# Layer 1's attention by eight heads at once, with the maximum subtracted ahead of the transposes

### Which function is being tuned?

```python
# layer 1, for one core: s = 256 tokens, 16 heads, dk = 8
q = (q_in @ Wq + bq).reshape(256, 16, 8); k, v alike from k_in
scores = einsum('qhd,khd->hqk', q, k) / sqrt(8)
scores = where(mask == 0, -1e9, scores)
attn = softmax(scores, axis=-1)
ctx = einsum('hqk,khd->qhd', attn, v).reshape(256, 128)
return ctx @ Wo + bo
# the block
x1 = layer_norm(tgt + mha(tgt, tgt), ln1)          # self-attention
x2 = layer_norm(x1 + mha(x1, memory), ln2)         # cross-attention
out = layer_norm(x2 + relu(x2 @ W1 + b1) @ W2 + b2, ln3)
# then the layer's mixture: a shared expert and 4 of 16 routed ones
```

### What does the change do?

A run of 16 heads is now two octets. Scores of eight heads go to four banks: four heads at a time, each on 32 rows, with float32 keys of which only one head in each group of 32 features is kept (km, made once for each attention by VectorE and ScalarE, or by GpSimd). All queries of a tile are used as they are. For each quad of four heads VectorE scales, masks and reduces as before; then the maximum is subtracted in SBUF, by GpSimd for three heads and by VectorE for the fourth. TensorE transposes these centred scores, and ScalarE takes the exponential on its way from PSUM, 512 columns at a time. The splits into bfloat16 parts, the trips through DRAM, the selected queries and the copies of the transposed weights go. The order of the steps (TURNS) is new, and some banks of the feed-forward block are others. In the diff the old bodies of the functions, shown above, are left out.

```diff
+OCTETS = 2
+AT_SCORES, AT_MAX, AT_WEIGHTS, AT_VALUES, AT_RESULT = (0, 2), (0, 1, 2, 3), (1, 3, 4, 5), (4, 6), (5, 7)
...
+UNIT_STEPS = AT_RESULT[1] + 1
...
-            + [("bias0", b, None)] + mix[4:7] + [("mask", b, None)] + mix[7:]
-            + [("back", b, "m0")] + norm(b, "X") + [("busy", b, 8), ("turn", b, None), ("k", b, 1), ("q", b, 1), ("v", b, 1),
-               ("split", b, "k"), ("split", 1, "q"), ("base", b, "sa")])
+            + [("bias0", b, None)] + mix[4:7] + [("mask", b, None), ("km", b, 2)] + mix[7:]
+            + [("back", b, "m0")] + norm(b, "X") + [("busy", b, 8), ("turn", b, None), ("k", b, 1), ("q", 0, 1), ("km", b, 1), ("v", b, 1),
+               ("q", 1, 1), ("v_aug", b, 1), ("base", b, "sa")])
 
 
...
-TURNS = [
-    10, 2, 2, 2, 1, 1, 2, 1, 1, 2, 1, 1, 1, 3, 1, 1, 1, 1, 2, 1, 1, 2, 1, 1, 1, 1, 1, 2, 4, 1, 1, 2, 2, 1, 2, 1, 1,
-    1, 1, 2, 2, 2, 2, 2, 3, 1, 2, 1, 1, 1, 1, 1, 2, 1, 2, 1, 1, 1, 5, 1, 1, 3, 2, 1, 1, 2, 1, 1, 1, 2, 1, 2, 2, 2,
-    1, 9, 1, 8,
-]
+TURNS = [5, 1, 2, 1, 1, 1, 1, 1, 1, 1, 1, 2, 2, 3, 1, 1, 1, 1, 1, 1, 1, 1, 2, 1, 1, 1, 3, 1, 4, 1, 4, 1, 3, 1, 4, 1, 3, 1, 3, 1, 1, 2, 3, 1, 1, 3, 1, 2, 1, 1, 2, 1, 1, 4, 1, 13, 1, 8]
...
+        k2_nat, km = sb("k2_nat", [P, SEQ]), sb("km", [P, 2, QUADS, SEQ])
+        q_l1 = sb("q_l1", [P, TILES, P])
...
-        sc_s, p_s = soft[:, 0:3, :], soft[:, 3:6, :]
+        sc_s = soft[:, :, :].rearrange("p k (j t) -> p (k j) t", j=2)
...
-        SCORE_BANKS, TURN_BANKS = (R[0], H[1]), R[1:3]
-        OWN_BANKS = ((R[0], H[1]), (H[0], Y))
+        SCORE_BANKS, TURN_BANKS = (R[0], H[0], H[1], Y), R[1:3]
...
+        def head_at(c, o, half):
+            return QUADS * c + 2 * o + half
+        def soft_slot(h, k):
+            return (4 * h + k) % 12
+        def top_slot(h, k):
+            return (4 * h + k) % HEADS
 
...
-            def save_q(run):
...
-            def split(n, full, parts, res, high, rest, mid, done):
...
+            def masked_keys():
+                g.wait_ge(k2_ready, 1)
+                for j in range(QUADS):
+                    t.done(g.tensor_scalar(km[:, 1, j, :], k2_nat[:, :], col[:, COL_ROW + j:COL_ROW + j + 1], None, ALU.mult), km_pool)
+            def unit(u, m0):
+                if u not in AT_MAX:
+                    return
+                h = 2 * m0 + AT_MAX.index(u)
+                for k in range(3):
+                    x = sc_s[:, soft_slot(h, k), :]
+                    g.wait_ge(scored, 4 * h + k + 1)
+                    t.done(g.tensor_scalar(x, x, nmax[:, top_slot(h, k):top_slot(h, k) + 1], None, ALU.subtract), centred)
...
+            def unit(u, m0):
+                if u in AT_VALUES:
+                    o = m0 + AT_VALUES.index(u)
+                    act.wait_ge(pv, o + 1)
+                    if o >= 2:
+                        act.wait_ge(o_turned, o - 1)
+                    t.done(act.activation(o_s[:, o % 2, :], O[:, 0:SEQ], ACT.Copy), o_saved)
+                if u in AT_WEIGHTS:
+                    h = 2 * m0 + AT_WEIGHTS.index(u)
+                    if h >= 4:
+                        act.wait_ge(pv, h // 2 - 1)
+                    for e in range(2):
+                        act.wait_ge(ptT, 2 * h + e + 1)
+                        t.done(act.activation(pT[:, (2 * h + e) % 8, :], TURN_BANKS[e][:, :], ACT.Exp, scale=-1.0), weights)
+            def queries(n, b, a):
+                act.wait_ge(q_proj, n + 1)
+                t.done(act.activation(q_l1[:, b, :], M[:, 0:P], ACT.Identity, bias=col[:, COL_BQ + a:COL_BQ + a + 1]), q_ready)
 
...
+                if kind == "km" and arg == 1:
+                    act.wait_ge(km_dve, 2)
+                    for j in (2, 3):
+                        t.done(act.activation(km[:, 0, j, :], K_BANKS[1][:, 0:SEQ], ACT.Identity, bias=col[:, COL_BKM + j:COL_BKM + j + 1],
+                                              scale=col[:, COL_ROW + j:COL_ROW + j + 1]), km_act)
...
+            def unit(b, a, u, m0, vs, queries_):
                 if u == 0:
+                    pe.wait_ge(q_ready, queries_)
+                    if a == 2:
+                        pe.wait_ge(km_pool, QUADS)
+                if u in AT_SCORES:
+                    i = AT_SCORES.index(u)
+                    o = m0 + i
+                    if a == 1:
+                        pe.wait_ge((km_dve, km_act)[i], 2)
+                    for half in range(2):
+                        for c in range(4):
+                            bank_ = SCORE_BANKS[c]
+                            mine = slice(32 * c, 32 * (c + 1))
+                            if half == 0:
+                                free(bank_)
+                            ins = pe.matmul(bank_[:, SEQ * half:SEQ * (half + 1)], q_l1[mine, b, :], km[mine, a - 1, 2 * i + half, :],
+                                            start=True, stop=True)
+                            if half:
+                                ins.then_inc(qk, 1)
+                                read_by(bank_, (scored, 8 * o + 2 * (c + 1)))
+                if u in AT_VALUES:
+                    i = AT_VALUES.index(u)
+                    o = m0 + i
+                    if i == 0:
+                        pe.wait_ge(v_ready, vs)
+                    pe.wait_ge(weights, 4 * (o + 1))
                     free(O)
                     for half in range(2):
                         for tc in range(TILES):
                             for c in range(4):
                                 at = SEQ * tc + P * half
+                                ins = pe.matmul(O[32 * c:32 * c + VCOL, P * half:P * (half + 1)], v_aug[:, a, tc, head_at(c, i, half), :],
+                                                pT[:, 4 * (o % 2) + c, at:at + P], start=tc == 0, stop=tc == 1)
                     ins.then_inc(pv, 1)
+                    read_by(O, (o_saved, o + 1))
+                if u in AT_WEIGHTS:
+                    h = 2 * m0 + AT_WEIGHTS.index(u)
+                    for e in range(2):
+                        bank_ = TURN_BANKS[e]
+                        free(bank_)
+                        for half in range(2):
+                            k = 2 * e + half
+                            if k < 3:
+                                pe.wait_ge(centred, 3 * h + k + 1)
+                            else:
+                                pe.wait_ge(centred_dve, h + 1)
+                            for tc in range(TILES):
+                                at = SEQ * tc + P * half
+                                ins = pe.transpose(bank_[:, at:at + P], sc_s[:, soft_slot(h, k), P * tc:P * (tc + 1)], idt[:, :])
+                        ins.then_inc(ptT, 1)
+                        read_by(bank_, (weights, 2 * h + e + 1))
+                if u in AT_RESULT:
+                    o = m0 + AT_RESULT.index(u)
+                    pe.wait_ge(o_saved, o + 1)
                     free(M)
                     for i in range(2):
+                        ins = pe.transpose(M[:, P * i:P * i + P], o_s[:, o % 2, P * i:P * i + P], idt[:, :])
                     ins.then_inc(o_turned, 1)
+                    read_by(M, (o_norm, o + 1))
...
+            def masked_keys():
+                v.wait_ge(k_proj, 2)
+                for j in range(2):
+                    t.done(v.tensor_scalar(km[:, 0, j, :], K_BANKS[1][:, 0:SEQ], col[:, COL_BK + 1:COL_BK + 2],
+                                           col[:, COL_ROW + j:COL_ROW + j + 1], ALU.add, ALU.mult), km_dve)
...
             def unit(b, a, u, m0):
+                if u in AT_MAX:
+                    i = AT_MAX.index(u)
+                    h = 2 * m0 + i
+                    if h >= 3:
+                        v.wait_ge(ptT, 2 * (h - 2))
+                    for e in range(2):
+                        c = 2 * (i % 2) + e
+                        v.wait_ge(qk, 4 * (h // 2) + c + 1)
+                        for half in range(2):
+                            k = 2 * e + half
+                            t.done(v.tensor_tensor_reduce(sc_s[:, soft_slot(h, k), :], SCORE_BANKS[c][:, SEQ * half:SEQ * (half + 1)],
+                                                          mbias[:, a - 1, b, :], -SCALE, BIG, ALU.add, ALU.min,
+                                                          nmax[:, top_slot(h, k):top_slot(h, k) + 1]), scored)
+                    x = sc_s[:, soft_slot(h, 3), :]
+                    t.settle(scored)
+                    t.done(v.tensor_scalar(x, x, nmax[:, top_slot(h, 3):top_slot(h, 3) + 1], None, ALU.subtract), centred_dve)
+                if u in AT_RESULT:
+                    g = AT_RESULT.index(u)
+                    v.wait_ge(o_turned, m0 + g + 1)
                     blocks = M[:, 0:SEQ].rearrange("p (n c) -> p n c", c=32)
                     serial(v.reciprocal(rsum[:, :], blocks[:, :, DH]))
+                    dst = A[:, b, :].rearrange("p (c j d) -> p j c d", c=4, d=DH)[:, 2 * g:2 * (g + 1), :, :]
                     src = blocks[:, :, 0:DH].rearrange("p (j c) d -> p j c d", j=2)
```

(113 more changed lines are left out.)

145 lines of the change are left out of this document (10 added, 135 removed).

### What does the profiler show before the change?

One profiled execution on the slowest core, in us unless ns is written; L12 is line 12 of the kernel. 1 busy time (PEld: TensorE's weight loads), 2 busy tenths in 40 slices (PEclk: granted clock), 3 DMA queues, 4 the chain that ended last, 5 costly groups with the idle time before them and its releaser, 6 DMA issues.

```text
span 180.1 us, 4497 instructions; the slowest of 8 cores (174.1 to 180.1 us)
## 1 busy us (share of the span) xinstructions
PE 145.5 (81%) x1658; PEld 115.5 (64%) x1658; DVE 104.7 (58%) x447; ACT 95.5 (53%) x252; POOL 23.3 (13%) x53
## 2 busy tenths in 40 slices
PE   0699998995899999948898983889598775876694
PEld 0387667875889999936465771546456554765684
DVE  1364455444515334555986985477259757887752
ACT  2333656652493335314797971388477734457620
POOL 6200005100300000004300001003000102115421
PEclk9999999997899999996999998599969998799969
DMA  5856778787630000000270000000200000000000
GB/s 133 188 176 199 204 233 234 153 248 199 184 66 0 4 0 0 0 2 15 54 190 10 0 0 4 4 0 22 66 4 0 4 0 2 2 0 4 16 0 15
DMA packets 6469, 11.85 MB, mean 66 GB/s; under 512 B 1664, under 2 KB 4368, under 8 KB 6304
## 3 DMA queue, kind: packets, MB, share of 16 engines
q1 hardware_dynamic: 6160, 11.37, 23.4%
q10 hardware_dynamic: 288, 0.20, 0.5%
HBM read 10.85 MB, written 0.72 MB: 64 GB/s over the span
## 4 chain that ended last, share of the span: by engine, by line
PE 55%; DVE 15%; ACT 9%; DMA 7%; issue 5%; SPq 5%; POOL 2%; DVEq 0%; ACTq 0%; POOLq 0%
PE bank L1172 8%; PE bank L1156 7%; PE bank L979 5%; PE bank L1213 4%; ACT soft L742 4%; DMA q_half<-q_dram 3%; PE bank L989 3%; PE bank L1003 3%; PE bank L1065 3%; PE bank L1092 3%; PE bank L1076 3%; SPq L475 2%; DVE soft L1448 2%; DMA xs<-x_in 2%; SPq L483 2%
## 5 line engine op out<-in xcount | busy, mean ns | idle before, releaser
L742 ACT ACTIVATE soft<-soft,nmax 128x256 f32<-128x256 f32 x64 | 27.8, 499 | 7.8 <-DVE nmax L1448 4.1
L1448 DVE CUSTOM_DVE_ANT_0 soft<-bank,mbias 128x256 f32<-128x256 f32 x64 | 24.1, 420 | 12.8 <-PE bank L1065 12.6
L1076 PE MATMUL bank<-idt,soft 128*128 128x128 f32 x128 | 20.8, 287 | 0.5 <-ACT soft L742 0.4
L1076 PEld LDWEIGHTS bank<-idt,soft 128*128 128x128 f32 x128 | 14.4, 144 | 7.1 <-issue 3.6
L710 ACT ACTIVATE soft<-hid,nmax 128x160 f32<-128x160 f32 (+7 forms) x32 | 10.7, 403 | 14.2 <-DVE nmax L1414 12.1
L1583 DVE SCALAR_TENSOR_TENSOR bs<-bank,comb,bs 128x128 f32<-128x128 f32 x30 | 9.1, 347 | 14.7 <-PE bank L1172 14.4
L1414 DVE CUSTOM_DVE_ANT_0 hid<-bank,shift_bias 128x160 f32<-128x160 f32 (+7 forms) x32 | 8.0, 305 | 11.8 <-PE bank L989 11.8
L1156 PE MATMUL bank<-xT,w_s 128*128 128x256 f32 (+1 forms) x64 | 13.6, 357 | 0.1
L1213 PE MATMUL bank<-xT,wm_s 128*128 128x128 f32 x72 | 11.7, 320 | 0.0
L1455 DVE COPY pT<-bank 128x512 f32<-128x512 f32 x16 | 11.0, 687 | 0.9 <-PE bank L1076 0.9
L1156 PEld LDWEIGHTS bank<-xT,w_s 128*128 128x128 f32 x64 | 10.5, 191 | 1.4 <-issue 0.3
(11 more groups left out here) (189 smaller groups left out, 283.7 us busy)
## 6 DMA issues: line engine op xcount, KB each, us to landing
w_s<-w_in SPq DMA_DIRECT2D x8, 512.0 KB, 5.0
wm_s<-wm_in SPq DMA_DIRECT2D x3, 576.0 KB, 5.4
k_stack<-k_dram SPq DMA_DIRECT2D x6, 192.0 KB
row<-rows_in SPq DMA_DIRECT2D x1, 640.0 KB, 6.4
q_half<-q_dram SPq DMA_DIRECT2D x6, 96.0 KB
wf_s<-wf_in SPq DMA_DIRECT2D x1, 512.0 KB, 5.1
wa_s<-wa_in SPq DMA_DIRECT2D x1, 384.0 KB, 4.2
k_dram<-k_parts SPq DMA_DIRECT2D x6, 64.0 KB, 3.1
```

Source lines behind the costliest of these rows:

```text
L742: t.done(act.activation(p_s[:, m % 3, lo:hi], sc_s[:, m % 3, lo:hi], ACT.Exp, bias=nmax[:, m % HEADS, j:j + 1], scale=-1.0), exped)
L1076: ins = pe.transpose(bank_[:, to:to + P], p_s[:, e % 3, lo:lo + P], idt[:, :])
L1448: t.done(v.tensor_tensor_reduce(sc_s[:, m % 3, lo:hi], bank_[:, at:at + SEQ], add, -SCALE, BIG, ALU.add, ALU.min, nmax[:, m % HEADS, j:j + ...
```

### How fast was the old version?

| | |
|---|---|
| Times of two runs | 181.04 and 183.36 us, median 182.2 us |
| Profiled execution | 181.97 us; span of its slowest core 180.1 us |
| Busy over the span | PE 145.5, DVE 104.7, ACT 95.5, POOL 23.3 us |
| First unit of tile 0 and of tile 1 in layer 1 begins (score matmul) | 83.67 and 95.67 us |
| Busy in 95 to 110 us | PE 12.33, DVE 11.67, ACT 11.26, POOL 0.45 us |
| Busy in 110 to 130 us | PE 14.27, DVE 11.79, ACT 11.03, POOL 1.56 us |
| Granted TensorE clock in 110 to 115 and 115 to 120 us | 0.61 and 0.71 of 2.4 GHz |
| ScalarE's sets of four exponentials in tile 0's first run begin | 88.19, 90.64 and 93.08 us |
| Starts of following VectorE reductions in one unit | 84.81, 85.15 and 85.50 us |

### Faster or slower?

Run time went up by 2.6%.

The change made the kernel slower: 188.77 us (median of 11 runs) against 182.02 us (10 runs), ratio 1.0258 with a 95% interval of 1.0193 to 1.0323. That it is slower is clear; whether by more than 2% is not, since the interval begins at 1.9%. The profiled execution took 189.36 us, and its slowest core spans 187.6 us, 7.5 us more than before.

A forecast was written before the change was run, and what follows sets the result against it. The prediction found no engine full in layer 1's attention and took the repeating chain of four heads, 2.44 us, as the pace. It summed 182 - 7 (quads) + 3 (filling, draining) - 10 (DRAM trips) = 168 us, likely 160 to 177.

The forecast's parts named there:

- The step that failed first: Layer 1 attention, GpSimd: three subtractions for four heads, each priced between a 396 ns cast and a 726 ns product, 1.2-2.2 us.
- Two microseconds for a quad: Layer 1 attention: four heads take 2.0 us instead of 2.44, giving 7 us over 16 quads.
- VectorE's own subtraction: Layer 1 attention, VectorE: one 287 ns subtraction added to four maxima, some 1.8 us for four heads.
- Ten microseconds for the trips through DRAM: Layer 1, keys and queries: DMA waits of 3.54 and 2.71 us, 2.65 us head selection, splits and issues; 10 us counted.
- Filling and draining: Layer 1 attention runs: the coarser groups of eight heads give back some 3 us at start and end.
- The tail: After attention, the merged tail: no worse, because TensorE's score work shrinks; no time given.
- the other side: Layer 1 attention: GpSimd at 0.73 us or more per subtraction, 2.5 us per quad, about 181 us; slower by over 2%: 0.04.

### Why was the prediction wrong?

The prediction was 168 us, likely between 160 and 177, with faster by over 2% at 0.89; measured were 188.77 us, a ratio of 1.026. (A quad is four heads; a run is one tile's attention over its 16 heads, and there are four runs.) The main cause is GpSimd's subtraction: a tensor_scalar of 128x256 in float32 with one scalar for each row takes it 922 ns, three for each quad are 2.73 us, and the quad's transposes wait for them. With these 48 instructions left out the kernel took 181.29 us; with the same subtraction written as a tensor_tensor of 630 ns, 183.02 us; with one of the three moved to VectorE, still 188.65 us; the kernel before, beside these three, 183.80 us. So the subtractions cost 5.0 us between the shortest executions (185.62 and 180.60) and 7.5 us between the medians, and most of that, 5.7 us by the medians, comes from the form of the instruction alone.

They are not all. Without them the slowest core is still above the forecast's upper end of 177 us. Of the 20.8 us between forecast and measurement the subtractions are 5 to 7.5, and the trips through DRAM, priced at 10 with what lay around them and worth 3.4 by themselves, up to 6.6; the rest is not divided further.

**The step that failed first.** The prediction put the subtraction "between the cast's 396 ns and the product's 726 ns", so 1.2 to 2.2 us for three. Neither row was a bound: no tensor_scalar on GpSimd stood in the trace of before, a conversion and a two-operand product did, and I took the two-operand form for the costlier one. It was the cheaper one. The Trainium skill, GPSIMD Engine Reference, section 4.1 (Engine selection), calls GpSimd's one-input operations roughly line-rate and two-input ones about half of VectorE's pace; the measurement decides otherwise for this form: 922 ns with one tensor input, 630 ns with two.

**Two microseconds for a quad.** From it came 2.0 us for a quad in place of 2.44, worth 7 us over 16 quads. In the changed kernel a quad takes GpSimd 2.73 us, and VectorE's maxima in the four runs span 39.6 us in sum against 38.7 before. With GpSimd's subtractions left out they span 35.3, which is 3.4 us less than before, half of the 7. There the first three runs gain 5.2 us (27.9 to 22.7), the 0.44 us for each of their twelve quads that the prediction counted; the fourth loses 1.8 (10.8 to 12.6), with tile 0's feed-forward block now inside it. The timeline of the changed kernel's first octet shows both the wait and what follows it:

```profile
85.16 0.42 DVE L1335 CUSTOM_DVE_ANT_0 soft<-bank,mbias 128x256 f32<-128x256 f32 x1 [1.12 <-PE bank L947]
...
85.69 5.42 POOL L537 TENSOR_SCALAR soft<-soft,nmax 128x256 f32<-128x256 f32 x6 [4.86 <-DVE nmax L1335]
...
86.76 0.41 PE L982 MATMUL bank<-idt,soft 128*128 128x128 f32 x2 [1.25 <-POOL soft L537]
...
87.57 0.69 PE L982 MATMUL bank<-idt,soft 128*128 128x128 f32 x2 [0.40 <-POOL soft L537]
...
88.56 1.09 PE L982 MATMUL bank<-idt,soft 128*128 128x128 f32 x4 [0.30 <-POOL soft L537]
88.62 0.39 DVE L1340 TENSOR_SCALAR soft<-soft,nmax 128x256 f32<-128x256 f32 x1
...
89.58 2.09 PE L947 MATMUL bank<-km,q_l 32*128 32x256 f32 x16
...
91.69 0.42 DVE L1335 CUSTOM_DVE_ANT_0 soft<-bank,mbias 128x256 f32<-128x256 f32 x1 [2.68 <-PE bank L947]
```

GpSimd works on six heads from 85.69 to 91.11 us. TensorE transposes a head when it is ready, so the first quad is through at 89.6, and the second octet's scores, behind it in TensorE's order, take 2.09 us at half clock (they take 1.15 us at full clock). VectorE, done with its part at 89.0, stands still until 91.69 us. The stall thus costs twice: as a wait, and through the granted clock of 0.50 in 90 to 95 us (the lower level, 1.2 GHz) after TensorE had been busy for 3.05 of the 5 us before. How much of the loss goes through the clock is open. With three extra products on TensorE ahead of each quad's transposes the clock was back at 1.00 in these stretches, and the kernel took 192.43 us; but the extra products cost 15.9 us of TensorE's busy time themselves.

**VectorE slowed beside GpSimd.** The prediction took 287 ns for VectorE's own subtraction. It lasted 487 ns in the mean beside GpSimd's tensor_scalar (389 to 596), 536 ns where each of the two engines made two of a quad's four subtractions, and 353 ns with none on GpSimd. So moving a head from GpSimd to VectorE gave nothing: 188.65 us, with VectorE on the chain and 2.77 us from one quad to the next. The Trainium skill, SBUF — State Buffer, section "SBUF: two separate sides", says that VectorE in some modes and GpSimd exclude each other at a shared pair of ports for a whole instruction. The trace agrees in so far as VectorE was delayed beside GpSimd's tensor_scalar, but by 134 ns in the mean (183 with two and two), not by a whole instruction of 922 ns, while GpSimd's subtractions took 922 ns in the median with VectorE's beside them and without. Beside GpSimd's tensor_tensor, which ran throughout them as well, 15 of 16 were not delayed (353 to 357 ns; one took 768). That the ports are the reason was not tested.

**Ten microseconds for the trips through DRAM.** The prediction added the waits on the chain, the selection of heads and what lay around them to 10 us. The kernel before with only the trips left out (tile 1 multiplied constants that stood ready) took 90.2 us from its first maximum to the end of the mixture, against 93.6: 3.4 us. What the splits and the selection of heads were worth was not measured. The error was to read waits on the chain as time that goes away. The longest pause between the runs, 10.9 us from the self-attention of tile 1 to the cross-attention of tile 0, holds no wait for a transfer, and it was 10.9 us with the trips left out as well. It is tile 1's drain and then tile 0's queries, which both kernels have placed behind it in the list of steps; the changed one has put tile 1's output projection between them as well. It is 11.5 us in the changed kernel and 11.0 without the subtractions: the head selection of 2.65 us in it is gone, and the projection and eight heads of scores at half clock (2.21 us before the first maximum, without the subtractions) stand in its place.

**Filling and draining.** This term, 3 us lost, held roughly: on the slowest cores it is 10.7 us from the last maximum to the last attention result against 7.2, and 10.0 without the subtractions; on most cores of these two executions it is 8.9 to 9.1. It stays without the subtractions, so it belongs to the rest of the change, the octets or the order of steps. The drain in the timeline of the changed kernel:

```profile
143.53 2.74 POOL L537 TENSOR_SCALAR soft<-soft,nmax 128x256 f32<-128x256 f32 x3
...
144.65 1.09 PE L982 MATMUL bank<-idt,soft 128*128 128x128 f32 x8
...
146.77 1.15 PE L982 MATMUL bank<-idt,soft 128*128 128x128 f32 x8 [1.03 <-ACT pT L641]
...
148.84 0.39 PE L762 MATMUL bank<-idt,ns 128*128 128x128 f32 x1 [0.71 <-DVE as_ L1350]
...
149.69 0.58 PE L1008 MATMUL bank<-wr_s,xT 128*128 128x16 f32 x2 [0.46 <-ACT xT L573]
...
150.20 1.90 PE L964 MATMUL bank<-pT,v_aug 128*9 128x128 f32 x32
```

After the last transposes at 147.9 us TensorE turns tile 0's normalised rows (148.84) and routes them (149.69), and takes tile 1's values only at 150.20, at half clock, though the exponentials that they need had ended at 148.8. That the order of steps is at fault here is read from the trace, and was not tried.

**The tail and the other side.** Score products on TensorE fell as forecast, from 18.2 us of busy time (6.8 + 5.4 + 6.0) to 11.9, and the tail, from the last attention result to the end, was to be no worse: it is 33.3 us against 31.9 on the slowest cores (granted clock 0.50 in 155 to 160 us and 0.70 in 160 to 170, against 0.95 and 1.00), but 29.9 us on five of the changed kernel's eight cores, against 31.3 to 32.1 on all before. The prediction named GpSimd's pace as the strongest way to the slower side, but priced it at 0.73 us for a subtraction and 181 us, and gave slower by over 2% only 0.04. The mechanism was seen and its size was not, and with 3.4 us in place of 10 from the trips there was little reserve to pay for it.

### What carries over to other kernels?

Price an instruction on GpSimd only by a row of the same operation with the same kinds of operands. A two-operand instruction is no upper bound for a one-operand one with a scalar for each row: here 922 ns against 630, and rewriting the one as the other gave back most of the loss. Before counting a transfer's wait on the chain as gain, look at what the next stage waits for when the transfer is gone; where an in-order list of steps puts the next stage behind another tile's drain, the wait changes its name and stays.

### What did the runs show of the hardware?

- GpSimd, 128x256 float32: tensor_scalar with a scalar for each row 922 ns in place (917 to 951; 918 ns for a product in layer 0), tensor_tensor with that scalar broadcast along the row 616 ns in the median (609 to 672), tensor_tensor of two full tensors 725 ns.
- VectorE's tensor_scalar of the same shape: 353 ns with GpSimd idle, 389 to 596 ns beside GpSimd's tensor_scalar, which took 922 ns with it and without, and 354 ns in the median beside its tensor_tensor (one of 16 took 768 ns).
- Sixteen float32 score products on 32 rows each, four row groups at once: 1.15 us at a granted clock of 1.00, 2.09 us at 0.50.
